# Rows of x normalised by GpSimd in place of ScalarE in a recurrence stage

## The edit

GpSimd writes `xn` with one operation on each group of 128 rows (`tensor_scalar`, times the scale and plus the offset of the row), right after it has worked out that scale and offset. ScalarE did the same with one activation on each group. The two parts of ScalarE's evacuations that stood around its normalisation become one.

```diff
--- before.py
+++ after.py
@@ -356,8 +356,13 @@
             def scale_x(t):
                 pool.wait_ge(x_stats, G * (t + 1))
 
-                wait(pool, xn_done, G * t)
                 scales(x_mv[:], x_sc[:], x_small, 4 * t, x_small)
+                pool.wait_ge(x_small, 4 * t + 4)
+                wait(pool, transposed, G * t)
+                after_wait(pool)
+                for j in range(G):
+                    pool.tensor_scalar(xn[:, j], x_in[:, j], x_sc[:, 0, j:j + 1], x_sc[:, 1, j:j + 1],
+                                       ALU.mult, ALU.add).then_inc(xn_done, 1)
 
             def scale_y(t):
                 pool.wait_ge(y_stats, G * (t + 1))
@@ -508,15 +513,6 @@
 
         @block.scalar
         def _(act):
-            def normalise(t):
-
-                for j in range(G):
-                    act.wait_ge(x_small, 4 * t + 4)
-                    wait(act, transposed, G * t)
-                    act.activation(xn[:, j], x_in[:, j], ACT.Identity, bias=x_sc[:, 1, j:j + 1],
-                                   scale=x_sc[:, 0, j:j + 1]).then_inc(xn_done, 1)
-
-            normalise(0)
             act.wait_ge(win_loaded, 16)
             hw = h[:].rearrange("p a c t -> p (a c t)").rearrange("p (k n) -> p k n", k=KC)
             for kc in range(KC):
@@ -608,7 +604,6 @@
                                    bias=y_sc[:, 1, j:j + 1], scale=y_sc[:, 0, j:j + 1]).then_inc(y_normed, 1)
 
             xt_high(0, range(G))
-            normalise(1)
             act.wait_ge(dve_consts, 4)
             evacuate(0, slice(None))
 
@@ -626,11 +621,7 @@
                 if not first(t):
                     y_normalise(t - 1)
                 if not last(t):
-                    evacuate(t + 1, slice(1, 6))
-                if not (isinstance(t, int) and t >= NT - 2):
-                    normalise(t + 2)
-                if not last(t):
-                    evacuate(t + 1, slice(6, None))
+                    evacuate(t + 1, slice(1, None))
 
             step(0)
             with act.Fori(0, (NT - 2) // 2 - 1) as i:
```

## What the kernel has to compute

```python
xn = layernorm(x)                                   # per row, eps 1e-5
xh = xn @ w_in + b_in                               # 512 -> 1024
gate_x = sigmoid(blockdiag(xh, w_gx) + b_gx)
gate_a = sigmoid(blockdiag(xh, w_ga) + b_ga)
a  = exp(complex(-8 * gate_a * softplus(a_real), a_imag * gate_a))
xc = sqrt(max(1 - |a|^2, 1e-6)) * gate_x * complex(xh[:512], xh[512:])
h  = linear recurrence h[s] = a[s] * h[s-1] + xc[s] over each sequence
x1 = x + layernorm(concat(h.real, h.imag) @ w_out + b_out)
```

## The kernel as it stood

| | |
|---|---|
| median of 3 runs | 3026.93 us (3025.29 to 3028.31) |
| the profiled execution's own time | 3028.82 us |
| span of the profile | 3026.9 us |
| PE (TensorE matmul) busy | 2830.1 us, 93% |
| DVE (VectorE) busy | 1594.3 us, 53% |
| ACT (ScalarE) busy | 1231.6 us, 41% |
| POOL (GpSimd) busy | 306.1 us, 10% |

### Its profile

The page is one execution under the profiler, slowest core; times in us unless marked ns, Lnnn a source line. Parts: engine busy times, 40 slices in busy tenths (PEclk is TensorE's granted clock), DMA queues, the critical chain, the costliest instruction groups (busy, mean ns, idle before and its releaser), DMA issues.

```text
span 3026.9 us, 32067 instructions
## 1 busy us (share of the span) xinstructions
PE 2830.1 (93%) x11136; PEld 2074.9 (69%) x11136; DVE 1594.3 (53%) x2365; ACT 1231.6 (41%) x1858; POOL 306.1 (10%) x553
## 2 busy tenths in 40 slices
PE   5898989888999977999999999999999999999998
PEld 4455555455555534888888887888887888888886
DVE  4999999999999996323123223123123223123122
ACT  6666667666666653323133122133132133133122
POOL 0111111111111111001001001001001001001000
PEclk8899999999999988999999999999999999999999
DMA  3011111111111013110010010010010010010000
GB/s 119 14 42 42 56 56 56 42 42 42 42 42 42 28 56 125 57 53 32 1 53 32 1 52 23 12 49 26 10 49 21 16 49 17 19 47 15 24 15 14
DMA packets 57897, 115.79 MB, mean 38 GB/s; under 512 B 3946, under 2 KB 4080, under 8 KB 57492
## 3 DMA queue, kind: packets, MB, share of 16 engines
q1 hardware_dynamic: 57748, 113.96, 10.9%
HBM read 80.40 MB, written 33.55 MB: 38 GB/s over the span
## 4 chain that ended last, share of the span: by engine, by line
PE 60%; issue 0%; POOL 0%; ACT 0%; DVE 0%; POOLq 0%; DVEq 0%; ACTq 0%
PE psum L1150 12%; PE psum L1152 12%; PE psum L1151 12%; PE psum L1204 8%; PE psum L1203 8%; PE psum L1202 8%; PE psum L1144 1%; PE psum L1201 1%; POOL y_sc L1097 0%; POOL y_sc L1099 0%; DVE y_bn L1390 0%; DVE hid_lo L1373 0%; ACT psum L1312 0%; ACT psum L1273 0%; ACT hid_hi L1290 0%
## 5 line engine op out<-in xcount | busy, mean ns | idle before, releaser
L1373 DVE TENSOR_TENSOR hid_lo<-psum,hid_hi 128x512 fp32r<-128x512 f32 x256 | 177.2, 692 | 577.5 <-ACT hid_hi L1290 577.5
L470 PE MATMUL psum<-wout,h 128*128 128x512 f32 x1024 | 476.1, 620 | 0.0
L1366 DVE SCALAR_TENSOR_TENSOR psum<-psum,b_s,xn 128x512 f32<-128x512 f32 x128 | 97.1, 759 | 707.8 <-PE psum L1152 707.8
L1150 PE MATMUL psum<-xt_hi,sw_hi 128*128 128x512 f32 x1024 | 406.1, 397 | 0.0
L1151 PE MATMUL psum<-xt_lo,sw_hi 128*128 128x512 f32 x1024 | 405.6, 396 | 0.0
L1152 PE MATMUL psum<-xt_hi,sw_lo 128*128 128x512 f32 x1024 | 405.4, 396 | 0.0
L470 PEld LDWEIGHTS psum<-wout,h 128*128 128x128 f32 x1024 | 205.8, 201 | 242.3 <-issue 239.0
L1290 ACT ACTIVATE hid_hi<-psum 128x512 fp32r<-128x512 f32 x256 | 153.4, 599 | 383.4 <-DVE psum L1366 372.6
L453 PE MATMUL psum<-xt_hi,w_hi 128*128 128x512 f32 x512 | 234.0, 457 | 51.3 <-ACT xh L550 33.8
L1264 ACT ACTIVATE xn<-psum,b_s 128x512 f32<-128x512 f32 x128 | 88.3, 690 | 424.8 <-PE psum L1152 424.6
L1152 PEld LDWEIGHTS psum<-xt_hi,sw_lo 128*128 128x128 f32 x1024 | 193.0, 188 | 47.0
(11 more groups left out here) (147 smaller groups left out, 4792.0 us busy)
## 6 DMA issues: line engine op xcount, KB each, us to landing
rows<-in_x SPq DMA_DIRECT2D x32, 1024.0 KB, 5.3
stage<-in_w SPq DMA_DIRECT2D x72, 256.0 KB, 3.2
x_rows<-rows SPq DMA_DIRECT2D x16, 1024.0 KB, 4.3
rows<-x_rows SPq DMA_DIRECT2D x16, 1024.0 KB, 5.5
out_rows<-rows SPq DMA_DIRECT2D x16, 1024.0 KB, 4.2
stage<-in_sw SPq DMA_DIRECT2D x24, 256.0 KB, 3.6
h<-in_w_in SPq DMA_DIRECT2D x1, 2048.0 KB, 10.0
wout<-in_w_out SPq DMA_DIRECT2D x1, 2048.0 KB, 12.3
```

Of the source, the lines that this page charges most:

```text
L470: mm = pe.matmul(bank, h[:, k // KC, k % KC, j * P:(j + 1) * P], wout[:, k], start=False, stop=(k == HC - 1))
L1150: pe.matmul(bank, w_hi[:, kc, at], xt_hi[:, kc], start=(kc == 0), stop=False)
L1373: dve.tensor_tensor(hid_lo[:, k % 2], bank, hid_hi[:, k % 2].bitcast(F32), ALU.subtract).then_inc(hid_lo_done, 1)
```

## Measured

The kernel now needs 0.64% more time.

The changed kernel takes 3045.99 us (median of 4 runs, 3045.57 to 3046.43) against 3026.39 us before (median of 4 runs) on the same chip: 19.6 us slower, ratio 1.0064, 95% interval 1.0052 to 1.0076. It lies inside the forecast range, 10 us under the forecast time of 3056. The profiled execution took 3046.43 us by its own time, with a span of 3044.6 us, 17.7 us over the span before.

The account below looks back on a forecast made before the run. The prediction took VectorE to set the pace (busy 239.62 of 250 us in the recurrence stage) and summed 3026.9 + 32 (scans held up by GpSimd) - 3 (start) = 3056 us, between 3036 and 3067.

Parts of the forecast that it names:

- Relieving ScalarE shortens no steady tile: Recurrence stage, steady tiles: taking 2.94 us per tile from ScalarE shortens nothing, since VectorE sets the pace.
- The two engines take turns at the scans: VectorE's eight scans per tile: GpSimd waits for a scan's end, then the next scan waits for GpSimd.
- 0.65 us lost per operation: Scans beside GpSimd's normalisations: each costs VectorE 0.65 us, scaled from a product's 2.1 us, bounded by its 0.774.
- 2.3 was forecast: Scans of a tile: about 3.5 of four normalisations meet scans, costing VectorE 2.3 us per tile.
- 32 was forecast for the 14: Fourteen of the sixteen tiles are normalised beside scans, adding 32 us in all.
- 3 us gained at the start: Kernel start: removing four ScalarE activations ahead of the first PSUM evacuation gives back some 3 us.
- GpSimd's later product and the next transposes keep slack: After the normalisations in a tile: GpSimd's later product and TensorE's next transposes still have slack.
- The forecast of 29 us: Whole kernel: the net loss forecast, 32 us added at the scans less 3 us at the start.
- The strongest way to the other side: Scans: one-input operations do not hold them up, only the start counts, 3024 us; chances 0.07 faster, 0.06 within 0.2%.

## Review

### Why the direction was right and the size too large

**Main cause.** The change is 19.6 us slower because GpSimd's normalisations run at the same time as VectorE's recurrence scans, and VectorE is the engine that paces the stage (239.6 of 250 us busy before, 238.1 after). The eight scans of a tile went from 11.59 to 12.65 us. With four operations of the same form and size added to GpSimd in the kernel before, and nothing moved away from ScalarE, the kernel took 3048.73 us against 3026.97: the cost comes from GpSimd's operations beside VectorE, not from who normalises. Between the two profiled executions, 17.7 us apart, the balance is -2.8 us at the start, +2.05 in the first tile, +13.8 in the scans of tiles 1 to 13, +4.1 in waits for ScalarE and +0.5 behind that.

**Relieving ScalarE shortens no steady tile: right.** ScalarE's busy time fell by 42 us. Still VectorE waited 4.1 us longer for it, because ScalarE's lateness comes from TensorE's late fourth transpose, not from its own load.

**The two engines take turns at the scans: right, with one correction.** It was read before the change from the longest scan, 3368 ns beside GpSimd's product of 128x1024, where the median was 1256. The forecast let GpSimd in at the end of the scan it had met. In the steady tiles one whole scan passes under each operation (2.67 us from start to end), and only the next is stretched. In the Trainium skill, "SBUF — State Buffer", section "Who interferes with whom" says that VectorE instructions with two inputs in SBUF contend with GpSimd instructions that read SBUF, that those with at most one such input, outside the two-port modes, do not, that the shared port pair is an exclusive lock, and that issue order decides which of the two blocks. This case agrees on who contends: the scans (two SBUF inputs) go from 1.25 to 1.57 us, while a normalisation that runs mostly beside an addition that reads PSUM takes 0.78 us. It agrees on the order where GpSimd did one operation of 128x2048 in place of four of 128x512: that one began 0.34 us ahead of a scan, and the scan took 2.78 us and ended 1.06 us after it. With the short ones the profile shows a scan that starts at 594.00 and runs unstretched, 1.25 us, though GpSimd's operation is shown from 592.99; GpSimd's start in a profile may be earlier than its first read, and no run here settles that.

**0.65 us lost per operation: this step failed.** It is 0.31. The forecast scaled the loss to a two-input product down by half and more, and bounded it by the whole duration of 0.774. The runs show two reasons. A held scan overlaps less than the whole operation: 0.50 us of one of 128x512 that takes 774 ns undisturbed, and 1.72 us of one of 128x2048 that takes 2056 ns. And it ends some 1.06 us after GpSimd is done (593.01 to 594.08; with the wide operation 597.96 to 599.02), though undisturbed it takes 1.25, so 0.19 us of its own time passes meanwhile. That leaves 0.31 and 1.53 us lost. All four operations of a tile met scans, the first only with its end (0.12 us). An estimate from the two lengths splits an operation into 0.35 us fixed and 0.43 us per 512 elements; the overlaps of 0.50 and 1.72 us are near the part that grows (0.43 and 1.71), so that part alone may be what keeps VectorE out. No run tests this by itself. The scans lost 1.06 us per tile where 2.3 was forecast, and 13.8 us in 13 tiles, with 2.05 us in the first, where 32 was forecast for the 14.

**3 us gained at the start: right.** It was 2.78 us by the trace, and with GpSimd normalising only the first two tiles the kernel took 3023.69 us against 3026.97.

**"GpSimd's later product and the next transposes keep slack": this failed, and hid part of the first miss.** In the steady tiles the transposes have slack against `xn` itself, but in the first tile GpSimd's four operations took 13.01 us and its product began at 110.29 us, not at 99.83, for which VectorE waited 2.90 us; the 1.8 us that the scans gained there without the product beside them hid part of it. In the later tiles VectorE waited 4.1 us more for ScalarE in all. In the clearest case TensorE idled 4.21 us in place of 3.12 before its output projection, the projection ran at a mean granted clock of 0.71 in place of 0.84 and took 9.83 us in place of 8.36, and the fourth transpose behind it made ScalarE, and then VectorE, late. Why these projections are longer stays open in part: over tiles 1 to 13 their mean went from 8.54 to 9.02 us, but in tile 12 the idle time grew from 4.77 to 5.85 us and the projection fell from 8.90 to 8.31. With that transpose moved ahead of the projection in both kernels, the changed one took 3029.65 us and the other 3015.99: 13.7 us apart, not 19.6. The forecast of 29 us thus had one term about twice too large and left out the 4.1 us of waits, so part of the nearness of 3056 to 3046 is luck.

**The strongest way to the other side** was that operations with one tensor input would not hold up scans, as the tiny ones had not. They do hold them up, by 0.31 us each at 128x512. Beside the tiny ones (128x4) the scans of the first tile stayed at 1.26 us. That these have next to no part that grows with size is the likely reason, not a tested one.

### What to carry to other kernels

An engine that is nearly idle is not free: before moving work to GpSimd, look at which VectorE instructions will run beside it, and prefer a place beside instructions that read PSUM, where a normalisation kept its 0.78 us. Price the overlap below the operation's whole duration (0.31 of 0.774 us and 1.53 of 2.06 were lost here), and look once more at what waits for GpSimd, whose operations took 3.5 times as long here. An operation of GpSimd already under way when VectorE arrives is the dearer case, so one wide operation can cost more than four short ones (1.43 against about 1.1 us per tile, means of tiles 1 to 13).

### What the runs showed of the hardware that was not expected

- A normalisation of 128x512 met by scans takes 2.67 us on GpSimd, but lengthens VectorE's scans by only 0.31 us: GpSimd does most of the waiting.
- The same output projection of 16 matmuls took 7.03 us to 9.83 us from tile to tile. An idle time longer by 1.1 us ahead of it came once with a mean granted clock of 0.71, not 0.84, and 1.47 us more (tile 7), and once with 0.84, not 0.79, and 0.59 us less (tile 12).
- Four transposes placed ahead of a projection, not three before and one behind, took 10.7 us off the kernel before (3026.70 to 3015.99) and about 16 us off the changed one (3045.99 to 3029.65, where the kernel before took 3026.39 and 3026.70).
